# A random-feature attention whose query product is turned round: the state becomes the weights, 512 tokens are streamed, and the result is transposed back

## The chip, the cores and the metric

The kernel runs on one NeuronCore of one Trainium2 chip. The metric is the device time of one execution in microseconds (us), lower being better. Engines are named as in the profile: PE is TensorE (its matmuls; PEld its weight loads), DVE is VectorE, ACT is ScalarE, POOL is GpSimd, SP is SyncE, which issues DMAs. All arithmetic is f32, partly on a rounded form of it (fp32r, called "hi" where a "lo" remainder is added by a second pass).

## The reference

Token embedding with RMS norm, then one attention layer with positive random features, then a mixture of eight experts with one expert per token. The part that the change touches is this, for 8 batches of 512 tokens, 192 channels, 12 heads of 16, 44 random features per head:

```python
q1 = softmax_kernel_features(q, proj_mat, is_query=True)    # exp(x.P - |x|^2/2 - max) + 1e-4
k1 = softmax_kernel_features(k, proj_mat, is_query=False)
kv = jnp.einsum('bhnm,bhnd->bhmd', k1, v)                   # the state
ksum = jnp.sum(k1, axis=2)
z = 1.0 / jnp.einsum('bhnm,bhm->bhn', q1, ksum)
out = jnp.einsum('bhnm,bhmd->bhnd', q1, kv) * z[..., None]
out = jnp.transpose(out, (0, 2, 1, 3)).reshape(B, N, C)
return out @ W_proj + b_proj
```

The result is added to the embedding. Then come a layer norm, the router's logits, the argmax expert of each token, and relu(x Wi) Wo of that expert times its probability.

## The kernel before

Everything is written by hand for each engine: five instruction streams that meet at semaphores, so the order inside a stream is the order of execution, and a waiting instruction holds up all that stands behind it on its engine. There are three stages.

1. *Keys and state* (up to about 112 us). For each batch, `step_a` computes the key features and values, and `state` accumulates the state of all heads in PSUM. The state is transposed (`take_state` on ACT, `flip_state` on PE) and stored by `keep_s` on DVE in `s_all`. Twelve heads with 44 features make 528 feature rows. They are held as four groups of three heads (132 rows each): 128 rows of each group as one chunk, and the four left-over rows of each group together as a fifth chunk.

2. *Queries* (112 to about 249 us). `step_b` runs once per batch b and overlaps three batches. For batch b + 1, PE computes scores and values (`queries`), DVE takes maxima (`q_max`) and shifts (`q_shift`), ACT squares and copies (`q_rest`). For batch b, PE makes the five feature chunks (`features`, 512 tokens as columns), ACT takes their exponential into `eq` (five chunks of 128 rows by 512 tokens, L776), and POOL adds the small constant to them in three instructions (L609, semaphore `eps_r`: chunks 0 and 1, chunks 2 and 3, chunk 4). Then `attend` multiplies: each block of 128 tokens of `eq` is the weights, and the state `kv` (128 x 102 or 128 x 68 columns) is streamed, five matmuls per block, two blocks per `pair` (L1552). DVE divides by the sum (`normalise`, L1127 and L1128). PE transposes (`attn_t`), ACT copies to `at`, PE multiplies by the output weights (`project`, L1573), and DVE adds the residual (`row_sums`, L1138) and takes the row statistics (`row_stats`). For batch b - 1, DVE routes (`route`, `route_slot`, `gate`) and POOL sends the finished rows to their expert's place in DRAM by four indirect DMAs (`send`, L568).

3. *Experts* (from about 249 us). 39 tiles of 128 rows are loaded, normed, multiplied by the weights of their expert in pairs (`hidden`, L1663 and L1668, and L1693), and written out by indirect DMAs from POOL (L639).

The orders that the prediction follows, in step b of the middle of the loop:

- PE: `features` 0, 1; then four times `queries(b + 1)` and, three times, `features` 2 to 4; `attend(b, 0)` with `earlier(b - 1)`, the prefix sums for the routing, inside; `attend(b, 1)`; `attn_t(b, 0)`; `shift_t(b + 1)`; `attn_t(b, 1)`; `project(b, 0)`; `x_t(b + 2)`; `project(b, 1)`.
- DVE: `row_sums(b - 1, 1)`, maxima, `row_stats(b - 1, 1)`, `route(b - 1)` mixed with maxima, `q_shift(b + 1)`, `route_slot(b - 1)`, `normalise(b, 0)`, `gate(b - 1)`, `normalise(b, 1)`, `split_x(b + 2)`, `row_sums(b, 0)`, `row_stats(b, 0)`.
- POOL: eps on chunks 0 and 1, `row_tail(b - 1)` (waits for `ve` of DVE, L1075), eps on chunks 2 and 3, `scaled(b + 2)`, eps on chunk 4, `spread(b + 1)`, `send(b - 1)`, `add_constant(b + 1)`, and last a wait until the four sends have landed. `send` waits for `slot_r`, which `gate` increments at L1121:

```python
def gate(b, u):
    dve.wait_ge(pexp_r, b + 1)
    link(v.tensor_reduce(psm[:], pexp[:], AX.X, ALU.add))
    v.reciprocal(row[u][:, :, R_GATE], psm[:]).then_inc(slot_r, 1)
```

- ACT: five exponentials mixed with `q_rest(b + 1)`, `pexp` (the router's exponential of b - 1), the copies of `at[0]`, `sdt` (the transposed shift), the state scaled for b + 1 (`scale_state`), `at[1]`, `xt`.

## Time and profile before

| | us |
|---|---|
| median of 3 runs | 447.44 |
| lowest, highest | 441.37, 449.99 |
| the profiled execution, its own time | 440.63 |
| its span, first to last instruction | 438.8 |
| PE busy | 402.0 (92%) |
| DVE, ACT, POOL busy | 240.4, 189.1, 196.3 |
| granted TensorE clock, mean | 0.971 |

The rows further down come from the one profiled execution. "Busy" is time in which at least one instruction of the engine runs. A weight load (PEld) overlaps the matmul before it, and a matmul's recorded end is modelled. An f32 matmul shows as more than one record. In a timeline, a row is a start, a length, the engine, line and operation, and in square brackets the idle time in front of it with what ended it.

### The profile page before, as it was taken

The page shows a single profiled execution, that of the slowest core. Times are in us where ns is not written, and L with a number is a line of the kernel's source. Part 1 is how long each engine was busy: PE and PEld are TensorE (multiplying, and loading weights), DVE is VectorE, ACT ScalarE, POOL GpSimd, SP SyncE. Part 2 cuts the span into 40 slices and gives each one's busy share as a digit, 9 for nine tenths or more (in the row PEclk, how much of TensorE's full clock was granted, in tenths as well). Part 3 has the DMA queues.
Part 4 walks back from the last instruction along what each step waited for, and adds up shares of the span by engine and source line. Part 5 has one row for each costly group of instructions (what it writes and reads, how often), then busy time and mean ns, then how long its engine had stood idle before and what let it go on. Part 6 is the DMA issues. An engine that isn't in the chain of part 4 may idle for free.

```text
span 438.8 us, 10194 instructions
## 1 busy us (share of the span) xinstructions
PE 402.0 (92%) x3110; PEld 367.7 (84%) x3111; DVE 240.4 (55%) x806; ACT 189.1 (43%) x442; POOL 196.3 (45%) x228
## 2 busy tenths in 40 slices
PE   8798998988999999999998879999999999999970
PEld 7686777766798988988987879999999999999970
DVE  3569888976568678677678772333223322332210
ACT  4366667764644634534442324422432243234100
POOL 7758887544414755656546442122212221221220
PEclk9979999999999999999999989999999999999995
DMA  6883120000489400100100413111101111111000
GB/s 126 25 188 18 14 16 5 1 1 1 125 212 326 131 31 10 38 19 21 39 10 31 106 59 100 43 50 49 33 23 48 47 46 37 55 47 36 20 25 0
DMA packets 28993, 24.26 MB, mean 55 GB/s; under 512 B 3487, under 2 KB 27091, under 8 KB 28962
## 3 DMA queue, kind: packets, MB, share of 16 engines
q1 hardware_dynamic: 24530, 16.33, 13.8%
q0 software_dynamic: 4432, 7.55, 9.0%
q8 instruction: 15, 0.25, 0.3%
q14 instruction: 16, 0.13, 0.1%
HBM read 15.81 MB, written 8.74 MB: 56 GB/s over the span
## 4 chain that ended last, share of the span: by engine, by line
PE 69%; DVE 14%; POOL 5%; issue 4%; ACT 2%; DMA 2%; SPq 1%; DVEq 1%; POOLq 0%; ACTq 0%
PE psum L1693 17%; PE psum L1663 12%; PE psum L1668 7%; PE psum L1552 6%; PE psum L1370 5%; PE psum L1573 4%; PE psum L1371 4%; PE psum L1651 2%; POOL basin_all L497 2%; PE psum L1532 2%; PE psum L1534 2%; PE psum L1407 2%; PE psum L1533 2%; DVE rmax L989 2%; DVE cnt L1094 1%
## 5 line engine op out<-in xcount | busy, mean ns | idle before, releaser
L639 POOL DMA_INDIRECT out<-ev_flat,oidx x39 | 39.0, 1000 | 127.3 <-DVE ev_flat L1305 73.8
L1693 PE MATMUL psum<-w_all,s_flat 128*128 x468 | 79.3, 326 | 0.0
L1693 PEld LDWEIGHTS psum<-w_all,s_flat 128*128 128x128 f32 x468 | 75.6, 190 | 0.1
L825 ACT ACTIVATE s_flat<-psum 128x384 f32<-128x384 f32 x78 | 32.0, 496 | 98.5 <-PE psum L1668 98.5
L1305 DVE SCALAR_TENSOR_TENSOR ev_flat<-psum,ev_flat 128x192 f32<-128x192 f32 x39 | 16.3, 418 | 101.1 <-PE psum L1693 101.1
L1663 PE MATMUL psum<-ev_flat,wi_room 128*128 128x128 f32 x468 | 56.9, 279 | 2.9 <-ACT ev_flat L801 2.9
L1663 PEld LDWEIGHTS psum<-ev_flat,wi_room 128*128 128x128 f32 x468 | 55.9, 195 | 3.1 <-issue 3.1
L568 POOL DMA_INDIRECT slots<-row,slot x32 | 33.1, 1034 | 43.7 <-issue 33.8
L1552 PE MATMUL psum<-kv,features_sb 128*128 128x102 f32 (+1 forms) x320 | 41.2, 284 | 2.0 <-POOL features_sb L609 1.8
L1552 PEld LDWEIGHTS psum<-kv,features_sb 128*128 128x128 f32 x320 | 39.5, 199 | 3.5 <-POOL features_sb L609 1.8
L497 POOL DMA_INDIRECT basin_all<-in_L_tok_basin_coords,idx x32 | 31.0, 968 | 9.9 <-issue 8.4
L1037 DVE TENSOR_REDUCE smax<-psum 128x6 f32<-128x264 f32 x64 | 26.2, 428 | 14.5 <-PE psum L1371 13.5
L1668 PE MATMUL psum<-ev_flat,wi_room 64*128 64x128 f32 x468 | 31.8, 282 | 0.0
L776 ACT ACTIVATE features_sb<-psum 128x512 f32<-128x512 f32 x40 | 23.9, 598 | 15.8 <-PE psum L1534 12.2
L1668 PEld LDWEIGHTS psum<-ev_flat,wi_room 64*128 64x128 f32 x468 | 28.0, 189 | 2.5 <-issue 0.2
L1169 DVE COPY wi_room<-w_all 128x768 f32 x39 | 21.8, 560 | 13.5 <-issue 12.3
L1370 PE MATMUL psum<-f_b_hi,xt 128*128 128x264 f32 (+1 forms) x96 | 27.8, 315 | 1.0 <-ACT xt L735 0.8
L609 POOL TENSOR_SCALAR features_sb<-features_sb 128x1024 f32<-128x1024 f32 (+1 forms) x24 | 21.9, 912 | 13.9 <-ACT features_sb L776 7.9
L1371 PE MATMUL psum<-f_b_lo,xt 128*128 128x264 f32 (+1 forms) x96 | 28.1, 303 | 0.0
L809 ACT ACTIVATE wi_room<-w_all 128x384 f32 x39 | 20.4, 524 | 8.9 <-issue 5.6
L1573 PE MATMUL psum<-wp,at 97*128 97x200 f32 (+1 forms) x128 | 24.1, 332 | 0.0
L989 DVE TENSOR_REDUCE rmax<-psum 128x1 f32<-128x528 f32 x32 | 22.5, 702 | 2.2 <-PE psum L1371 2.1
(260 smaller groups left out, 803.9 us busy)
## 6 DMA issues: line engine op xcount, KB each, us to landing
w_all<-in_L_ffn_wo SPq DMA_DIRECT2D x8, 576.0 KB, 8.3
ev_flat<-slots SPq DMA_DIRECT2D x39, 102.0 KB, 2.0
w_all<-in_L_ffn_wi SPq DMA_DIRECT2D x16, 192.0 KB, 3.5
w_all<-in_L_ffn_wi SPq DMA_DIRECT2D x16, 96.0 KB, 3.6
slots<-blank SPq DMA_DIRECT2D x8, 102.0 KB, 2.3
slots<-blank SPq DMA_DIRECT2D x1, 714.0 KB, 6.0
out<-ev_flat,oidx POOLq DMA_INDIRECT x39, 2.3
basin_all<-in_L_tok_basin_coords,idx POOLq DMA_INDIRECT x32, 3.9
```

The costliest lines, as they stand in the source:

```text
L497: g.indirect_dma_start(out=basin_all[:, b, j, :], out_offset=None, in_=coords, in_offset=bass.IndirectOffsetOnAxis(ap=idx[:, b, j:j + 1], ...
L568: g.indirect_dma_start(out=slots, out_offset=bass.IndirectOffsetOnAxis(ap=slot[u][:, j:j + 1], axis=0), in_=row[u][:, j, :], in_offset=Non ...
L639: g.indirect_dma_start(out=out_rows, out_offset=bass.IndirectOffsetOnAxis(ap=oidx[u][:, 0:1], axis=0), in_=orow[u], in_offset=None, bounds ...
L825: a.activation(hid[u % 2][k].rearrange("p (g r) n -> p r g n", r=2)[:, r], bank(hb[k][r], DF // 2).rearrange("p (g n) -> p g n", n=P), ACT ...
L989: link(v.tensor_reduce(rmax[u][:, j:j + 1], psum[:, q:q + 2, 0:HALF], AX.XY, ALU.max))
L1370: mm(dst, lhsT=lhsT, rhs=f_hi[name][:, c0:c1], start=True, stop=False)
L1371: return mm(dst, lhsT=lhsT, rhs=f_lo[name][:, c0:c1], start=False, stop=True)
L1552: ins = mm(where, lhsT=eq[:, i, j * P:(j + 1) * P], rhs=weights, start=jj == 0 and i == 0, stop=jj == 1 and i == CH - 1, skip_group_check= ...
L1573: ins = mm(psum[:, (7, 5)[pair], jj * EXT:(jj + 1) * EXT], lhsT=at[pair][0:rows, (jj * 2 + k) * P:(jj * 2 + k + 1) * P], rhs=wp[0:rows, k, ...
L1663: mm(psum[:, hb[k][f % 2], f // 2 * P:(f // 2 + 1) * P], lhsT=wi_now[u][k][:, f * P:(f + 1) * P], rhs=xe[k][:, f % 2, :], start=f < 2, sto ...
L1668: ins = mm(psum[:, hb[k][f % 2], f // 2 * P:(f // 2 + 1) * P], lhsT=wi_now[u][k][r, DF + f // 2 * P:DF + (f // 2 + 1) * P], rhs=xe[k][r, 1 ...
L1693: ins = mm(bank(yb[k], D), lhsT=hid[u % 2][k][:, f, :], rhs=wo_all[:, bass.ds(e, 1), f, :].rearrange("p e n -> p (e n)"), start=f == 0, st ...
```

## The change

The query product is turned round. In `attend(b, u, k)` the weights are now 64 columns of `kv` (51 of a group's state, the rest zeros or neighbours that are not read), and the 512 tokens of `eq` are streamed. Groups 2k and 2k + 1 go to the two halves of the output rows of one PSUM bank. The left-over features of each group get a row block of 32 of their own (`left_row`), and are multiplied by a second pair of matmuls from 32 rows each. The result has state columns as rows and tokens as columns, so ACT copies it to the new buffer `num_t` (two copies of 128 x 512), and the new `by_token` on PE transposes it back in eight transposes of 128 x 128. `normalise` reads that form.

Orders change around it. `attend(b, 0)` waits for all three eps additions and for `row_sums` of the batch before. `features` 0 and 1 of the next batch move from the start of the step to behind `by_token`, with their exponentials; `shift_t` and `x_t` move ahead of `by_token`; both `attn_t` and both `project` come last. `split_x` on DVE moves ahead of `route_slot`. Outside of the query stage: `flip_state` transposes 128 columns for the left-over features where it took 8, `keep_s` does them in one instruction instead of two, `left_over` has four copies instead of eight, `kv` grows from 425 to 472 columns; `gate` of the last batch moves behind the tile table, with its exponential behind ACT's first relus; and in the expert stage POOL waits for the output DMA of four tiles back instead of one (`LAG`). Some PSUM banks change place, which is left out here.

```diff
-N_S = N_MAIN + NG * VC
+LEFT0 = N_MAIN + GV - VC
+MH = P // 2
+N_S = LEFT0 + (NG - 1) * VC - (GV - VC) + MH
...
-    return g % 2 * (P // 4) + g // 2 * LEFT
+    return g * (P // NG)
...
+        num_t = early("num_t", [P, 2, SEQ], F32, "B")
...
-        ROT, NPAIR = 8, -(-NT // 2)
+        ROT, NPAIR, LAG = 8, -(-NT // 2), 4
...
             pool.sem_inc(sent_r, 1)
-            pool.sem_inc(fin_r, ROT - 1)
+            pool.sem_inc(fin_r, ROT - LAG)
 
...
-                if has(t, -1, NT):
-                    pool.wait_ge(fin[(u - 1) % ROT], (h + (1 if u else 0)) * 16)
+                if has(t, -LAG, NT):
+                    pool.wait_ge(fin[(u - LAG) % ROT], (h + (1 if u >= LAG else 0)) * 16)
...
+                if isinstance(b, int) and b == 0:
+                    act.wait_ge(s_zero, 1)
                 by_group = PS[:, 0:2 * GF].rearrange("p (k f) -> p k f", k=2)
                 a.activation(s_t[:, 0:2 * P].rearrange("p (k f) -> p k f", k=2), by_group[:, :, 0:P], ACT.Copy)
-                a.activation(s_t[:, 2 * P:].rearrange("p (k m) -> p k m", k=2), by_group[:, :, P:GF], ACT.Copy).then_inc(st_ev, 1)
+                a.activation(s_t[:, 2 * P:].rearrange("p (k i c) -> p k i c", k=2, i=2)[:, :, :, 0:LEFT], bc(by_group[:, :, P:GF], 2, 2),
+                             ACT.Copy).then_inc(st_ev, 1)
 
...
+            def exponential(b, u, i):
+
+                act.wait_ge(fm_r, b * CH + (i + 1))
+                a.activation(eq[:, i, :], bank(3 + (CH * u + i) % 2), ACT.Exp).then_inc(fe_r, 1)
+
             def step_b(b, h, u):
                 more = has(b, 1)
                 n = first_t(b)
-                for i in range(CH):
-                    act.wait_ge(fm_r, b * CH + (i + 1))
-                    a.activation(eq[:, i, :], bank(3 + (CH * u + i) % 2), ACT.Exp).then_inc(fe_r, 1)
-                    if more and i == 1 and has(b, -1):
-                        act.wait_ge(h1_r, b * TPB)
-                    if more and 1 <= i < 4:
-                        q_rest(b + 1, 1 - u, i - 1)
-                if more:
-                    q_rest(b + 1, 1 - u, TPB - 1)
+                if more and has(b, -1):
+                    act.wait_ge(h1_r, b * TPB)
+                for j in range(TPB):
+                    if more:
+                        q_rest(b + 1, 1 - u, j)
+                    if j < 3:
+                        exponential(b, u, j + 2)
                 if has(b, -1):
 
                     act.wait_ge(dscl_r, b)
                     a.activation(pexp[:], dscl[:], ACT.Exp).then_inc(pexp_r, 1)
+                for k in range(2):
+                    act.wait_ge(xk_r, b * 2 + (k + 1))
+                    a.activation(num_t[:, k, :], bank((5, 7)[k]), ACT.Copy).then_inc(x_ev, 1)
+                    if more and k == 0:
+                        evacuate(n, sdt[0:2 * H, :], T3[0:2 * H, :])
+                if has(b, 2):
+                    evacuate(n + 1, xt[u], T)
+                if more:
+                    scale_state(b + 1, 1 - u)
+                    exponential(b + 1, 1 - u, 0)
+                    exponential(b + 1, 1 - u, 1)
+                n = n + (2 if has(b, 2) else 1 if more else 0)
                 evacuate(n, at[0][0:KC, :], T[0:KC, :])
-                if more:
-                    evacuate(n + 1, sdt[0:2 * H, :], T3[0:2 * H, :])
-                    scale_state(b + 1, 1 - u)
-                evacuate(n + 2 if more else n + 1, at[1][0:KC, :], T4[0:KC, :])
-                if has(b, 2):
-                    evacuate(n + 3, xt[u], T)
-
+                evacuate(n + 1, at[1][0:KC, :], bank(5)[0:KC, :])
+
...
-            act.wait_ge(dscl_r, NB)
-            a.activation(pexp[:], dscl[:], ACT.Exp).then_inc(pexp_r, 1)
...
+                    act.wait_ge(dscl_r, NB)
+                    a.activation(pexp[:], dscl[:], ACT.Exp).then_inc(pexp_r, 1)
...
-                n = 2 * LEFT
-                for i in range(2):
-                    r = slice(i * (P // 4), i * (P // 4) + n)
-                    src = PS[0:n, 2 * P + i * (P // 2) + (GH - 1) * VC:2 * P + i * (P // 2) + GV]
-                    ins = v.tensor_tensor(left(s_all[r, b, :]).rearrange("p (k i) v -> p k i v", k=2)[:, :, i, :], bc(src, 1, 2),
-                                          bc(mask4[r].rearrange("p (k i) -> p k i", k=2)[:, :, i], 2, VC), ALU.mult)
+                src = PS[:, 2 * P:3 * P].rearrange("p (i f) -> p i f", i=2)[:, :, (GH - 1) * VC:GV]
+                ins = v.tensor_tensor(left(s_all[:, b, :]).rearrange("p (k i) v -> p k i v", k=2), bc(src, 1, 2),
+                                      bc(mask4.rearrange("p (k i) -> p k i", k=2), 3, VC), ALU.mult)
                 ins.then_inc(s_free, 1)
 
...
-                link(v.reciprocal(zr[:, pair, :], ek4[:, :, HD]))
-                v.tensor_tensor(attn[pair][:].rearrange("p j (h d) -> p (j h) d", d=HD), ek4[:, :, 0:HD],
-                                bc(zr[:, pair, :], 2, HD), ALU.mult).then_inc(norm_r, 1)
+                ek4 = bank((5, 7)[pair]).rearrange("p (g c) -> p g c", c=MH)[:, :, 0:GV].rearrange("p g (h v) -> p g h v", v=VC)
+                by_head = zr[:, pair, :].rearrange("p (g h) -> p g h", h=GH)
+                link(v.reciprocal(by_head, ek4[:, :, :, HD]))
+                v.tensor_tensor(attn[pair][:].rearrange("p j (g h d) -> p (j g) h d", h=GH, d=HD), ek4[:, :, :, 0:HD],
+                                bc(by_head, 3, HD), ALU.mult).then_inc(norm_r, 1)
 
...
                     between()
                 if more:
                     q_shift(b + 1)
+                if has(b, 2):
+                    split_x(b + 2, u)
...
                     normalise(b, 1)
-                if has(b, 2):
...
-
...
             dve.wait_ge(table_r, 1)
...
                     nc.tensor.transpose(PS[:, k * P:(k + 1) * P], s_t[:, k * P:(k + 1) * P], ident)
-                nc.tensor.transpose(PS[0:2 * LEFT, 2 * P:3 * P], s_t[:, 2 * P:], ident).then_inc(st_r, 1)
...
-            def attend(b, u, pair):
-                if pair == 0:
+            def attend(b, u, k):
+
+                if k == 0:
                     pe.wait_ge(kvb_r, b + 1)
-                    pe.wait_ge(eps_r, b * 3 + 2)
-                for jj in range(2):
-                    j = 2 * pair + jj
-                    if j == 1 and has(b, -1):
-                        earlier(b - 1)
-                    for i in range(CH):
-                        where = psum[:, (5, 2)[pair], jj * H * VC:(jj + 1) * H * VC]
-                        c0 = min(i, 2) * GV
-                        r0 = i * 2 * GV if i < NG - 1 else N_MAIN - 2 * GV
-                        where, weights = ((where[:, c0:c0 + 2 * GV], kv[u][:, r0:r0 + 2 * GV]) if i < NG else
-                                          (where.rearrange("p (g v) -> p g v", g=NG)[:, :, (GH - 1) * VC:GV], kv[u][:, N_MAIN:N_S]))
-                        if j == 0 and i == CH - 1:
-                            pe.wait_ge(eps_r, b * 3 + 3)
-                        ins = mm(where, lhsT=eq[:, i, j * P:(j + 1) * P], rhs=weights, start=jj == 0 and i == 0,
-                                 stop=jj == 1 and i == CH - 1, skip_group_check=True)
-                ins.then_inc(ek_r, 1)
+                    pe.wait_ge(eps_r, b * 3 + 3)
+                    if has(b, -1):
+                        pe.wait_ge(h1_r, b * TPB)
+                dst = bank((5, 7)[k])
+                for i in range(2):
+                    g = 2 * k + i
+                    mm(dst[i * MH:(i + 1) * MH], lhsT=kv[u][:, g * 2 * GV:g * 2 * GV + MH], rhs=eq[:, g, :], start=True, stop=False)
+                for i in range(2):
+                    g = 2 * k + i
+                    r, c0 = slice(left_row(g), left_row(g) + P // NG), LEFT0 + g * VC - (GV - VC)
+                    ins = mm(dst[i * MH:(i + 1) * MH], lhsT=kv[u][r, c0:c0 + MH], rhs=eq[r, NG, :], start=False, stop=True)
+                ins.then_inc(xk_r, 1)
+
+            def by_token(b):
+
+                pe.wait_ge(x_ev, b * 2 + 2)
+                for pair in range(2):
+                    for jj in range(2):
+                        j = 2 * pair + jj
+                        for k in range(2):
+                            c0 = (2 * jj + k) * P
+                            ins = nc.tensor.transpose(psum[:, (5, 7)[pair], c0:c0 + P], num_t[:, k, j * P:(j + 1) * P], ident)
+                    ins.then_inc(ek_r, 1)
 
             def attn_t(b, pair):
                 pe.wait_ge(norm_r, b * 2 + (pair + 1))
-                dst = bank((6, 4)[pair])
+                dst = bank((6, 5)[pair])
                 for jj in range(2):
                     for k in range(2):
...
 
                 pe.wait_ge(t_ev, n)
-                if pair == 0:
...
                     for k in range(2):
...
             def step_b(b, h, u):
                 more = has(b, 1)
                 n = first_t(b)
-                pe.wait_ge(t_ev, n)
-                features(b, u, 0)
                 if isinstance(b, int) and b == NB - 1:
                     pe.wait_ge(carry_r, B1 + 1)
-                    pe.wait_ge(h1_r, (NB - 2) * TPB + 2)
                     mm(counts1, lhsT=ones[:], rhs=carry[:], start=True, stop=True).then_inc(total1_r, 1)
-                features(b, u, 1)
                 for j in range(TPB):
                     if more:
                         queries(b + 1, 1 - u, j)
                     if j < 3:
                         features(b, u, j + 2)
-                if not more:
-                    pe.wait_ge(h1_r, b * TPB)
                 attend(b, u, 0)
                 if more:
                     pe.wait_ge(qsq_r, b * TPB + 2 * TPB)
+                if has(b, -1):
+                    earlier(b - 1)
                 attend(b, u, 1)
-                attn_t(b, 0)
                 if more:
                     shift_t(b + 1)
-                attn_t(b, 1)
-                project(b, 0, n + 1)
                 if has(b, 2):
                     x_t(b + 2, u)
-                project(b, 1, n + 3 if more else n + 2)
-
+                by_token(b)
+                if more:
+                    pe.wait_ge(t_ev, n + 1)
+                    features(b + 1, 1 - u, 0)
+                    features(b + 1, 1 - u, 1)
+                if has(b, 2):
+                    pe.wait_ge(t_ev, n + 2)
+                attn_t(b, 0)
+                attn_t(b, 1)
+                n = n + (2 if has(b, 2) else 1 if more else 0)
+                project(b, 0, n + 1)
+                project(b, 1, n + 2)
+
+            pe.wait_ge(t_ev, first_t(0))
```

## Rows read from the trace of the kernel before

**Rows 1.** The page, part 1: busy us, share of the span and instructions of each engine.

```profile
PE 402.0 (92%) x3110; PEld 367.7 (84%) x3111; DVE 240.4 (55%) x806; ACT 189.1 (43%) x442; POOL 196.3 (45%) x228
```

**Rows 2.** The page, part 5: groups; busy us, mean ns of one, idle before.

```profile
L1552 PE MATMUL psum<-kv,features_sb 128*128 128x102 f32 (+1 forms) x320 | 41.2, 284 | 2.0 <-POOL features_sb L609 1.8
...
L776 ACT ACTIVATE features_sb<-psum 128x512 f32<-128x512 f32 x40 | 23.9, 598 | 15.8 <-PE psum L1534 12.2
```

**Rows 3.** Timeline of PE's weight loads, one batch from 197.9 us.

```profile
197.93 0.19 PEld L1532 LDWEIGHTS psum<-xt,f_b_hi 128*128 128x128 f32 x1
...
199.25 0.19 PEld L1370 LDWEIGHTS psum<-f_b_hi,xt 128*128 128x128 f32 x1
...
204.76 1.04 PEld L1552 LDWEIGHTS psum<-kv,features_sb 128*128 128x128 f32 x8
206.07 0.30 PEld L1552 LDWEIGHTS psum<-kv,features_sb 128*128 128x128 f32 x2 [0.27 <-POOL features_sb L609]
...
210.42 0.46 PEld L1561 LDWEIGHTS psum<-cst,attn 128*96 128x96 f32 x4
...
213.36 0.53 PEld L1504 LDWEIGHTS psum<-cst,split 128*128 128x128 f32 x4
213.86 1.32 PEld L1573 LDWEIGHTS psum<-wp,at 96*128 96x128 f32 x8
```

**Rows 4.** Timeline of POOL, from the first send to the last eps.

```profile
159.36 1.11 POOL L568 DMA_INDIRECT slots<-row,slot  x1 [4.47 <-issue]
...
166.53 1.05 POOL L609 TENSOR_SCALAR features_sb<-features_sb 128x1024 f32<-128x1024 f32 x1 [1.25 <-DMA slots<-row,slot]
167.69 1.05 POOL L601 TENSOR_TENSOR row<-ve,neg_half 128x4 f32<-128x4 f32 x1
...
170.11 0.61 POOL L559 TENSOR_TENSOR xs<-basin_all,scales 128x256 f32 x1
170.81 0.65 POOL L609 TENSOR_SCALAR features_sb<-features_sb 128x512 f32<-128x512 f32 x1
```

**Rows 5.** Timeline of all engines, from the products to the next send.

```profile
207.15 3.54 PE L1552 MATMUL psum<-kv,features_sb 128*128 128x102 f32 x30
...
208.98 0.30 DVE L1127 RECIPROCAL zr<-psum 128x24 f32<-128x24 f32 x1
...
210.00 0.18 DVE L1121 RECIPROCAL row<-psm 128x4 f32<-128x4 f32 x1
...
211.38 1.11 POOL L568 DMA_INDIRECT slots<-row,slot  x1 [4.53 <-issue]
```

**Rows 6.** Timeline of DVE, from `row_sums` to `ve`.

```profile
198.34 0.76 DVE L1138 SCALAR_TENSOR_TENSOR row<-h,ratio,psum 128x200 f32<-128x200 f32 x2
199.92 0.77 DVE L1037 TENSOR_REDUCE smax<-psum 128x6 f32<-128x264 f32 x2 [0.82 <-PE psum L1371]
...
202.01 0.16 DVE L1075 TENSOR_SCALAR ve<-row 128x4 f32<-128x4 f32 x1
```

**Rows 7.** Timeline of POOL: first and last eps on chunk 4, the last loop's first send.

```profile
119.47 0.62 POOL L609 TENSOR_SCALAR features_sb<-features_sb 128x512 f32<-128x512 f32 x1
...
228.42 1.11 POOL L568 DMA_INDIRECT slots<-row,slot  x1 [4.66 <-issue]
...
236.50 1.74 POOL L609 TENSOR_SCALAR features_sb<-features_sb 128x1024 f32<-128x1024 f32 x2 [0.36 <-ACT features_sb L776]
```

**Rows 8.** Timeline of PE: the state product of one batch, 64 output rows each.

```profile
88.84 2.02 PE L1407 MATMUL psum<-ek,vp 128*64 128x132 f32 x32
```

**Rows 9.** The chain that ended last, at the start of the experts.

```profile
256.06 0.23 ACT pexp L819
...
258.56 4.21 PE psum L1663 x24
```

**Rows 10.** Two windows of 2 us; PEclk is the granted clock's share of 2.4 GHz.

```profile
236.00:238.00 2.00, 0.72 (x5) 0.35 (x4) 1.86 (x6) 0.90 (x2) 1.56 (x3) 1.00 0.00 0
240.00:242.00 2.00, 2.00 (x12) 2.00 (x11) 1.76 (x14) 0.23 (x1) 0.00 (x0) 0.50 0.00 0
```

38 lines of the change are left out of this document (21 added, 17 removed).

## The prediction

> **What bounds the kernel now.** I read the page first: TensorE (PE) is busy for 92% of the span, POOL for less than half [rows 1]. That share is an average over three stages, and the change lies in the middle one, the query stage, so I went to that stage's timelines, engine by engine, and looked at one batch in each. The reader is to see three things in them.
>
> First, PE is nearly gap-free there. In the step that begins at 197.9 us it waits 0.27 us for POOL at the left-over features (206.07), and about 0.7 elsewhere, so that 16.2 us of its step are work; the step is 17.2 us, from the feature matmuls at 197.93 to the end of the projections of 1.30 us that start at 213.86 [rows 3].
>
> Second, the product that the change rewrites. `attend` makes 20 matmuls per batch and the page counts 320 records for 8 batches [rows 2]: 40 per batch, so an f32 matmul is two records. Thirty of them take 3.54 us from 207.15 [rows 5], 0.114 us each with the next group hard behind, 0.23 us per matmul of 102 columns, 4.6 us for all 20.
>
> Third, POOL, which looks idle on the page, goes round a closed loop. Call E the end of its last eps addition of a batch (`eps_r` 3), and G the end of `gate` on DVE, which releases `send`. From the first send record (159.36) POOL does four indirect DMAs and `add_constant`, waits until the four have landed, adds eps to groups 0 and 1 (166.53), does `row_tail` (167.69), eps again, `scaled` (170.11) and the last eps, which ends at 171.46: 12.1 us with no wait but the landing [rows 4]. In front of it stands the gap from G (210.18) to the first send record (211.38), 1.2 us here and 0.9 to 1.0 in other steps [rows 5]; I take 1.0. So G to the next E is 13.1 us. E to G is 4.2 us: the matmul that waited for E started at 206.07, and the reciprocal at 210.00 ends at 210.18 [rows 3, 5]. Together 17.3 us: the loop is as long as the step. It isn't slack that a longer E to G could use.
>
> **The change, part by part.** *Attention product.* Each `attend(k)` has a pair of matmuls over all 128 rows and a pair over 32 rows, each of 64 output rows and 512 columns. No 512-column f32 matmul is in the trace. The 200-column one of `project` takes two records of 0.163 (8 in 1.30 us) [rows 3], 1.63 ns a column; with the fixed part of some 0.04 us that the 102- and 200-column ones show between them, 512 columns are 0.87 us. Are two halves of the array used at once? The state product, also 64 output rows in alternate halves, has 32 records of 132 columns in 2.02 us, 0.056 us each, where 132 columns one after another at that rate would be 0.11 [rows 8]: yes. So a pair is 0.87 and an `attend(k)`, which I call A, 1.75 us: 3.5 for both against 4.6. Bounds: below 1.66 (the pure rate); above 2.6 if the 32-row pair goes one after the other, for which no row has the shape.
>
> The tiling switches between 128-row and 32-row tiles inside A, four times a batch; the trace has the state product follow full-width matmuls with no gap beyond 0.2 us, so I add nothing. The Trainium skill (TensorEngine Tiling (Array Packing), Key Properties) says that changing the tiling mode drains the engine. By that rule each switch would add about a matmul's tail, 0.3 us by rows 3 and 5, so some 1.2 us a batch, and the sum below would be 8 us longer.
>
> *Transposes back.* Eight at 0.125 (the four from 213.36 end their issue when the projections start at 213.86) [rows 3]: 1.0 us. PE's work thus goes from 4.6 to 4.5 us: nothing gained.
>
> *What is now between E and G.* Before, normalising batch b's first half needed only the ten products of its two token blocks, and most of `attend` lay behind it or beside it. Now `attend(0)` waits for all three eps, and `normalise(b, 0)`, which stands ahead of `gate(b - 1)` on DVE, waits for `by_token`, which waits for both copies out of PSUM. Step by step from E: PE's start 0.05; A; `earlier` four short records at 0.114, 0.45; A; `shift_t` 0.42 (four transposes, like the 0.46 from 210.42, less what overlaps) [rows 3] and the tail of its last matmul 0.27 (the products end at 210.69, when PE had begun its next weights at 210.42) [rows 3, 5]. ACT has `num_t` 0 long out, but the copy of `sdt` stands ahead of the second `num_t` copy in its program: two copies of 512 columns, 0.6 each as the exponentials have it [rows 2], and 0.07 of hand-overs; PE's four transposes of pair 0 with tail 0.05 + 0.5 + 0.27; `normalise` start to `gate` end 1.20 (208.98 to 210.18) [rows 5] and 0.04. Sum 4.5 + 2A = 8.0 us, against 4.2. `split_x`, moved ahead of `route_slot` (0.8 us of DVE), is hidden: DVE reaches `normalise` at about E + 2.6. `add_constant` grows from 425 to 472 columns, hidden in the wait for landing behind it [rows 4].
>
> So a full round is 8.0 + 13.1 = 21.1 us, against 17.3.
>
> *The other way round, over PE.* `by_token` starts at E + 6.0, ends 7.0; `features` 0 and 1 of the next batch take 1.3 (197.93 to 199.25) [rows 3], to 8.3; `attn_t(0)` to 8.75; `normalise(1)` is done at G + 0.95, so `attn_t(1)` ends at 9.4; ACT, behind two exponentials, copies `at` at 9.2 to 10.3; two projections of 1.30 [rows 3] end at E + 12.4, call it S'. PE then has queries and three features, 5.5 us (199.25 to 204.76) [rows 3], so it is ready at E + 18: about 3 us idle before POOL lets it go. DVE from `row_sums` (198.34) to `ve` (202.01) takes 3.67 us, of which 0.82 was waiting for features that are now ahead [rows 6]: `ve` at S' + 3.3, the power at + 3.5, and POOL from there to the last eps 3.77 (167.69 to 171.46) [rows 4]: S' + 7.3 = E + 19.7. So even without the sends the round would be over 19 us.
>
> **The sum.** The first E is at 120.09, the last at 238.24: 118.15 us for seven rounds [rows 7]. After: round 0 has no `earlier` and no send, so it goes by the second way, 19.3 (19.7 less 0.45); four of 21.1; one without `scaled`, 0.7 less (170.11 to 170.81) [rows 4], 20.4; in the last `row_tail` stands behind the eps, first send record to E 9.82 (228.42 to 238.24) [rows 7] + 1.0 + 8.0 = 18.8. Sum 142.9: +24.8. Behind the last E: two A, copies and `by_token` against 20 products that ran mostly at half clock [rows 10], about +0.6. Table of the last batch: ACT's first relu waited behind `pexp` at 256.06 until PE could start the second pair at 258.56 [rows 9]; without it 1.8 us sooner, of which 1 is given back, since the rows of tile 7 land no earlier: -0.8. The state stage's DVE instructions, three per batch to two, and four copies fewer once: -0.3. `LAG` frees POOL, which is idle in the expert stage: 0. Together +24.3 on 440.6, the profiled execution's own time: 465. That execution lies 7 us under the median of 447.4; I add 3 for that and for what the clock may cost now and then: **468 us**.
>
> **Rivals.** *The clock falls in most rounds.* In step 7 PE was busy for only 0.72 of the two us from 236, and from 240 to 242 was granted 0.50 of its clock, the lower level of 1.2 GHz; the low stretch lasted some 3 us [rows 10]. The idle time before `attend` is now some 3 us in every round. A half-clock stretch of 3.3 us costs 1.65 at most, and it lies between E and G: seven times 1.65 is 11.6, 476 us. For it: the one row; against it: PE is dense in the queries ahead. 0.25.
>
> *The 32-row pairs, or the mode switches, cost their full price.* A is 2.6: 1.7 us a round, 12 in all, 477 us. The state product speaks against, nothing in the trace has 32 rows. A drain at each change of tiling, the rule of the Trainium skill named above, would be most of such a price. 0.13.
>
> *Other side: the new order pays.* PE's order fills each wait: features stand before `attn_t`, both projections come together. If nothing but PE set the step, its 16.2 us of work would replace 17.3, over seven steps 7.7 us less, and 0.8 less in the tail: 432 us. It decides once G to E takes under 8.2 us (16.2 less 8.0). Four sends and the landing alone, 159.36 to 166.53, are 7.2 [rows 4], and eps, power, eps and eps follow. Only if the landing wait shrank or the sends' records overstate POOL. 0.11.
>
> *It fits:* E to G is less than I think (DVE or ACT already late before), and the round stays near 17.5: 442 us. 0.09.
>
> **How the numbers follow.** My forecast, POOL's round at 21 us with the clock mostly high, has 0.42: 457 to 471. With the clock rival and the costly pairs the slow cases hold 0.80 and reach to 484. The cases below 445 are left out, 0.20. Range 452 to 484. Two per cent is about what a measurement of this kernel can tell from no change: slower 0.80, within 2% 0.10, faster 0.10.
>
> **What would show it.** In the changed profile: eps end to eps end 21 us in steps 2 to 5; PE's idle before the first `attend` matmul, released by POOL's eps, 2 to 3 us; `gate` end 8 us behind E; four pairs of 512-column matmuls in 3.5 us; eight transposes in 1.0; PE's busy share in the stage near 77%. I am wrong if the sends no longer stand between `gate` and the next eps, if the step stays at 17 us, or if `attend` takes well over 2 us each.

## The result and the profile after

| us | before | after |
|---|---|---|
| median of 4 runs | 444.79 | 479.64 |
| lowest, highest | 441.37, 449.99 | 476.79, 481.46 |
| the profiled execution, its own time | 440.63 | 480.17 |
| its span | 438.8 | 478.3 |

The ratio is 1.079, 95% interval [1.071, 1.086]: slower, as forecast, and inside the range of 452 to 484, but 12 us above the 468 that I gave. (Ratios leave disturbed executions out, so they need not be the quotient of two medians.) The page of the changed kernel, parts 1 and 5, stands against [rows 1, 2]:

```profile
PE 424.7 (89%) x2982; PEld 352.9 (74%) x2983; DVE 240.8 (50%) x794; ACT 196.7 (41%) x458; POOL 196.7 (41%) x229
...
L572 POOL DMA_INDIRECT slots<-row,slot x32 | 32.7, 1021 | 78.2 <-issue 58.0
...
L1563 PE MATMUL psum<-features_sb,kv 128*64 128x512 f32 x64 | 18.5, 656 | 10.8 <-issue 5.6
```

PE is busy 22.7 us longer than before, yet its share fell, and no other engine's rose: it is mostly waiting that grew. POOL's sends show it: 78.2 us of idle time stand in front of them, where the page of the kernel before has 43.7:

```profile
L568 POOL DMA_INDIRECT slots<-row,slot x32 | 33.1, 1034 | 43.7 <-issue 33.8
```

The timeline of POOL over one round, from the last eps of one batch over the first send to the last eps of the next (answers to [rows 4]):

```profile
211.69 0.65 POOL L613 TENSOR_SCALAR features_sb<-features_sb 128x512 f32<-128x512 f32 x1
...
221.51 1.11 POOL L572 DMA_INDIRECT slots<-row,slot  x1 [8.33 <-issue]
...
226.45 1.21 POOL L587 TENSOR_TENSOR kv<-kv,ev_flat 128x472 f32<-128x472 f32 x1
228.25 1.05 POOL L613 TENSOR_SCALAR features_sb<-features_sb 128x1024 f32<-128x1024 f32 x1 [0.59 <-DMA slots<-row,slot]
229.41 1.05 POOL L605 TENSOR_TENSOR row<-ve,neg_half 128x4 f32<-128x4 f32 x1
...
232.53 0.65 POOL L613 TENSOR_SCALAR features_sb<-features_sb 128x512 f32<-128x512 f32 x1
```

The eps before this ended at 212.34 (E), this one at 233.18: a round of 20.84 us. Between them, PE of the same round (answers to [rows 3, 5]):

```profile
212.39 1.08 PE L1563 MATMUL psum<-features_sb,kv 128*64 128x512 f32 x4 [1.04 <-POOL features_sb L613]
213.40 1.07 PE L1567 MATMUL psum<-features_sb,kv 32*64 32x512 f32 x4
214.41 0.39 PE L1606 MATMUL psum<-cnt,cst 128*128 128x8 f32 x2
214.65 0.37 PE L1607 MATMUL psum<-carry,ones 128*128 128x8 f32 x2
214.95 1.08 PE L1563 MATMUL psum<-features_sb,kv 128*64 128x512 f32 x4
215.96 1.07 PE L1567 MATMUL psum<-features_sb,kv 32*64 32x512 f32 x4
...
218.73 1.09 PE L1578 MATMUL psum<-cst,num_t 128*128 128x128 f32 x8 [0.72 <-ACT num_t L799]
```

The two other engines that stand between E and the gate, first ACT's timeline:

```profile
217.61 0.59 ACT L742 ACTIVATE sdt<-psum 24x512 fp32r<-24x512 f32 x1 [1.58 <-PE psum L1539]
218.10 0.57 ACT L799 ACTIVATE num_t<-psum 128x512 f32<-128x512 f32 x1
```

and then DVE's:

```profile
219.42 0.31 DVE L1143 RECIPROCAL zr<-psum 128x24 f32<-128x24 f32 x1 [3.38 <-PE psum L1578]
219.76 0.56 DVE L1144 TENSOR_TENSOR attn<-psum,zr 128x384 f32<-128x384 f32 x1
220.24 0.17 DVE L1135 TENSOR_REDUCE psm<-pexp 128x4 f32<-128x32 f32 x1
220.44 0.18 DVE L1136 RECIPROCAL row<-psm 128x4 f32<-128x4 f32 x1
```

The whole loop can be read off these: E 212.34, products to 216.96, second `num_t` copy out at 218.67 because `sdt` is ahead of it, transposes, `normalise`, `gate` done at 220.62 (G), first send 0.9 later. E to G is 8.3 us, where it was 4.2; G to the next E is 12.6.

Cut at the first and the last E, each execution has three parts. "First E" and "last E" are POOL's eps on chunk 4 of batches 0 and 7, as in [rows 7]; the last two rows are the first and the third experiment below.

| profiled execution | start to first E | seven rounds | last E to end | span |
|---|---|---|---|---|
| before | 120.1 | 118.15 | 200.6 | 438.8 |
| after | 129.5 | 142.76 | 206.0 | 478.3 |
| after, gate first | 123.3 | 138.95 | 204.2 | 466.4 |
| after, 9 matmuls at the start | 120.6 | 142.69 | 205.95 | 469.2 |

So 24.6 us came in the rounds, 9.4 ahead of them and 5.4 behind. The first of these I had forecast (24.8), the others not.

**The 9.4 us at the start.** PE's timeline of the kernel before, two of its first products (and two later ones, for the end):

```profile
4.26 0.56 PE L1324 MATMUL psum<-pw,inv_d 96*96 96x72 f32 x4 [0.25 <-DVE pw L864]
...
8.60 1.45 PE L1356 MATMUL psum<-wqkv,gt 96*128 96x384 f32 x4
...
249.99 2.92 PE L1663 MATMUL psum<-ev_flat,wi_room 128*128 128x128 f32 x24 [0.78 <-ACT ev_flat L801]
...
418.98 6.12 PE L1693 MATMUL psum<-w_all,s_flat 128*128 x36
```

and the two products in the changed one:

```profile
4.41 0.91 PE L1339 MATMUL psum<-pw,inv_d 96*96 96x72 f32 x4 [0.39 <-DVE pw L883]
...
11.96 2.77 PE L1371 MATMUL psum<-wqkv,gt 96*128 96x384 f32 x4
```

The same 384-column products take 1.45 us in one and 2.77 in the other. POOL's first power, which waits for what follows from them, starts at 18.61 before; in POOL's timeline of the changed kernel it is 6.5 us later:

```profile
25.13 1.73 POOL L509 TENSOR_TENSOR scales<-pow_in,neg_half 128x8 f32<-128x8 f32 x1 [6.54 <-DVE pow_in L916]
```

The granted clock stands at 1.00 in the windows from 2 to 18 us in both kernels, so that column does not show it; the durations do. The other 2.9 of the 9.4 us are lost later in the state stage, where this execution has two stretches at a clock of 0.50 (48 to 50 us and 106 to 109) that the one of before does not have; what each of them costs was not traced.

**The 5.4 us at the end.** PE's timeline from the last step on:

```profile
272.37 1.43 PE L1563 MATMUL psum<-features_sb,kv 128*64 128x512 f32 x4 [3.18 <-issue]
...
276.58 1.98 PE L1563 MATMUL psum<-features_sb,kv 128*64 128x512 f32 x4
...
290.02 2.25 PE L1693 MATMUL psum<-ev_flat,wi_room 128*128 128x128 f32 x18 [0.78 <-ACT ev_flat L820]
...
313.02 0.66 PE L1681 MATMUL psum<-cst,ev_flat 128*128 128x128 f32 x4 [3.62 <-DVE ev_flat L1177]
...
461.19 6.12 PE L1723 MATMUL psum<-w_all,s_flat 128*128 x36
```

and windows of 2 us over the same step (columns as in [rows 10]):

```profile
270.00:272.00 2.00, 0.00 (x0) 0.00 (x0) 1.86 (x5) 0.00 (x0) 1.84 (x3) 1.00 0.00 0
272.00:274.00 2.00, 1.63 (x6) 0.50 (x8) 1.79 (x10) 0.00 (x0) 1.47 (x3) 0.74 0.00 0
274.00:276.00 2.00, 2.00 (x6) 0.39 (x4) 1.31 (x10) 0.41 (x2) 0.00 (x0) 0.50 0.00 0
...
284.00:286.00 2.00, 2.00 (x9) 1.61 (x8) 1.09 (x3) 1.11 (x2) 1.30 (x2) 0.50 0.07 21
```

In the last step there are no queries of a next batch, so PE has nothing between the early features and `attend(7)`: 3.18 us idle, then a granted clock of 0.50 for some 13.6 us, from 273 to between 286 and 287. In the kernel before it was 0.50 for some 3.4 us there [rows 10]. The first `hidden` of the experts starts 17.8 us behind the last E, where it was 11.75 (238.24 to 249.99). Against these 6.0 us stand 2.7 at the far end: from the end of PE's last product to the end of the span it is 11.0 us now (467.3 to 478.3) and was 13.7 (425.1 to 438.8). The rest, about 2 us, lies in the first expert tiles: the second pair starts 6.2 us behind the first instead of 8.6 (258.56 less 249.99) [rows 9], but PE then waits 3.62 us for the rows of tile 7 at 313.02 and 0.67 more behind it.

### The profile page after: what moved, and what is told of

Same layout as the page of the kernel before. It is cut to its first block, busy times and chain, and to the rows that moved or that the text cites. A ratio compares the mean times of both kernels' runs of the same rounds, so it can differ in the third digit from the quotient of the medians.

```text
span 478.3 us, 9943 instructions
## 1 busy us (share of the span) xinstructions
PE 424.7 (89%) x2982; PEld 352.9 (74%) x2983; DVE 240.8 (50%) x794; ACT 196.7 (41%) x458; POOL 196.7 (41%) x229
## 3 DMA queue, kind: packets, MB, share of 16 engines
q1 hardware_dynamic: 24530, 16.33, 12.4%
## 4 chain that ended last, share of the span: by engine, by line
PE 47%; issue 2%; ACT 2%; DVE 1%; DMA 1%; POOLq 0%; SPq 0%; DVEq 0%; ACTq 0%; POOL 0%
PE psum L1723 16%; PE psum L1693 10%; PE psum L1698 6%; PE psum L1596 2%; PE psum L1681 2%; PE psum L1567 2%; PE psum L1563 2%; PE psum L1578 1%; DMA slots<-row,slot 1%; PE psum L1549 1%; PE psum L1385 1%; PE psum L1551 1%; PE psum L1550 1%; PE psum L1386 1%; ACT num_t L799 0%
## 5 line engine op out<-in xcount | busy, mean ns | idle before, releaser
L643 POOL DMA_INDIRECT out<-ev_flat,oidx x39 | 37.9, 972 | 124.7 <-DVE ev_flat L1320 89.1
L1723 PE MATMUL psum<-w_all,s_flat 128*128 x468 | 80.9, 331 | 0.7 <-issue 0.7
L1723 PEld LDWEIGHTS psum<-w_all,s_flat 128*128 128x128 f32 x468 | 77.1, 193 | 1.0 <-issue 0.9
L572 POOL DMA_INDIRECT slots<-row,slot x32 | 32.7, 1021 | 78.2 <-issue 58.0
L1693 PE MATMUL psum<-ev_flat,wi_room 128*128 128x128 f32 x468 | 55.6, 275 | 1.2 <-ACT ev_flat L820 1.2
L1693 PEld LDWEIGHTS psum<-ev_flat,wi_room 128*128 128x128 f32 x468 | 54.7, 192 | 1.4 <-issue 1.4
L1385 PE MATMUL psum<-f_b_hi,xt 128*128 128x264 f32 (+1 forms) x96 | 30.9, 346 | 3.5 <-DVE smax L1052 2.3
L1185 DVE COPY wi_room<-w_all 128x768 f32 x39 | 22.0, 565 | 20.9 <-issue 20.7
L1563 PE MATMUL psum<-features_sb,kv 128*64 128x512 f32 x64 | 18.5, 656 | 10.8 <-issue 5.6
L747 ACT ACTIVATE h<-psum 128x200 f32<-128x200 f32 x32 | 10.8, 337 | 37.6 <-DVE row L1154 23.8
L1385 PEld LDWEIGHTS psum<-f_b_hi,xt 128*128 128x128 f32 x96 | 18.0, 187 | 11.1 <-DVE smax L1052 9.2
L1596 PE MATMUL psum<-wp,at 97*128 97x200 f32 (+1 forms) x128 | 24.5, 344 | 1.7 <-ACT at L742 1.7
L1596 PEld LDWEIGHTS psum<-wp,at 97*128 97x128 f32 (+1 forms) x128 | 22.2, 195 | 3.5 <-ACT at L742 3.5
```

The costliest lines, as they stand in the source:

```text
L572: g.indirect_dma_start(out=slots, out_offset=bass.IndirectOffsetOnAxis(ap=slot[u][:, j:j + 1], axis=0), in_=row[u][:, j, :], in_offset=Non ...
L643: g.indirect_dma_start(out=out_rows, out_offset=bass.IndirectOffsetOnAxis(ap=oidx[u][:, 0:1], axis=0), in_=orow[u], in_offset=None, bounds ...
L1385: mm(dst, lhsT=lhsT, rhs=f_hi[name][:, c0:c1], start=True, stop=False)
L1563: mm(dst[i * MH:(i + 1) * MH], lhsT=kv[u][:, g * 2 * GV:g * 2 * GV + MH], rhs=eq[:, g, :], start=True, stop=False)
L1596: ins = mm(psum[:, (7, 5)[pair], jj * EXT:(jj + 1) * EXT], lhsT=at[pair][0:rows, (jj * 2 + k) * P:(jj * 2 + k + 1) * P], rhs=wp[0:rows, k, ...
L1693: mm(psum[:, hb[k][f % 2], f // 2 * P:(f // 2 + 1) * P], lhsT=wi_now[u][k][:, f * P:(f + 1) * P], rhs=xe[k][:, f % 2, :], start=f < 2, sto ...
```

## The experiments

The theory: POOL's closed loop sets the round, the change lengthens its stretch E to G, and two other things add what the sum missed, a slow start and a slow last step. The rivals: PE's product or its mode switches set the round; the start belongs to the change; the end is the moved `gate` or `LAG`. All diffs are against the changed kernel unless told otherwise; the kernel before ran beside them with a median of 450.07 to 450.08 us. "Rounds" is always the sum of the seven in the profiled execution.

**1. Gate ahead of both halves of `normalise`.**

```diff
-                    normalise(b, 0)
                     if prior:
                         gate(b - 1, 1 - u)
+                    normalise(b, 0)
```

> The changed kernel with one edit on DVE: gate(b - 1) stands ahead of normalise(b, 0) in every step, so the release of POOL's four sends no longer waits for the product, its two copies and the transposes. My theory (POOL's closed loop sets the round): from the last eps to the gate drops from 8.3 us to about 4, POOL's own loop to some 16.7 us, and the round falls from 20.9 us to what the second way round allows, 19.0 to 19.8 (product, copies, transposes, projections, row statistics, ve, POOL's power and last two eps). Over six rounds that is 7 to 11 us less: 470 us. The first send record should follow the eps by about 5 us instead of 9.2. Rival 1 (PE's work in its new order sets the round, POOL only follows): the round stays at 20.9 and the time at 479 to 480. Rival 2 (the sends were all that was wrong): the round returns to 17.5, 458 us.

Median 471.66 (468.19 to 476.94). Rounds 138.95, the third to fifth 20.9, 20.4 and 20.3, not the 19.0 to 19.8 I expected. (Its first power is at 18.93; the 2.7 us by which its first E is later than in kernel 3 are lost further on in the state stage, which I didn't trace.) The sends start 4.9 us behind E (184.46 to 189.37) instead of 9.2, yet only 0.5 us a round comes of it, since POOL then stands at `row_tail`. Its timeline:

```profile
196.08 1.04 POOL L613 TENSOR_SCALAR features_sb<-features_sb 128x1024 f32<-128x1024 f32 x1 [0.56 <-DMA slots<-row,slot]
201.14 1.05 POOL L605 TENSOR_TENSOR row<-ve,neg_half 128x4 f32<-128x4 f32 x1 [4.01 <-DVE ve L1090]
```

So the second way of the prediction, over PE's projections and DVE's `ve`, is real and nearly as long as the first: 20.4 us, where I had worked out 19.7.

**2. The second `num_t` copy ahead of `sdt`.**

```diff
-                    if more and k == 0:
-                        evacuate(n, sdt[0:2 * H, :], T3[0:2 * H, :])
+                if more:
+                    evacuate(n, sdt[0:2 * H, :], T3[0:2 * H, :])
```

> The changed kernel with one edit on ACT: the second copy of the product out of PSUM (num_t) stands ahead of the copy of sdt, instead of behind it. In the profile of the changed kernel ACT sits idle until PE's shift_t is done and copies sdt first, so the transposes start about 1.2 us later than the second product would allow. Theory (everything between last eps and gate lies in POOL's loop): transposes start 1.1 us sooner, each of the six full rounds is 1.0 to 1.2 us shorter (19.8 instead of 20.9), the time about 6 to 7 us less, 473. Rival (PE sets the round and hides the copies): no change, within 1 us.

Median 472.43 (464.16 to 475.01); the profiled execution is one that started late (first power at 26.93), but its rounds stand apart from that: 136.84, 0.85 less per round, where I had expected 1.0 to 1.2. The copy lies on both ways, so both get shorter.

**3. Nine matmuls at the start instead of six.**

```diff
-            keep_warm(6)
+            keep_warm(9)
```

> The changed kernel with nine matmuls on constants at PE's very start instead of six, and nothing else. In the profiled execution of the changed kernel PE's matmuls from 4.4 to 20 us came at half rate (four of the first product in 0.91 us, 0.56 in the profile of before), and POOL's first power was 6.5 us later than before. Theory A (the clock at the start depends on a small gap ahead of the first real matmul, which the change made longer): with the gap filled the clock is high from 4 us on, POOL's first power comes at about 19 us instead of 25, and the time is 6 us less, 473. Theory B (that part is chance from one execution to the next, and shows in some executions of before as well, whose times spread over 8 us): the start varies as before, and the median stays within 3 us of 479.

Median 472.71 (471.05 to 473.82), 6.9 less than the changed kernel had in the executions measured before it. First power at 18.55, first E at 120.56, rounds 142.69, as above: only the start moved. The last step still ran at half clock, with the same 3.18 us of idle time ahead of it. The kernels 5 to 7 and 10 to 12 are built on this one.

**4. The kernel before, with its gate behind the second half of `normalise`.** This lengthens E to G with nothing else changed.

```diff
-                    if prior:
-                        gate(b - 1, 1 - u)
                     normalise(b, 1)
+                    if prior:
+                        gate(b - 1, 1 - u)
```

> The kernel before with one edit on DVE: gate(b - 1) stands behind normalise(b, 1) instead of between the two, in steps 1 to 6. Nothing of the product is changed. The second half's products end at 210.69 in the profile, so gate ends about 1.8 us later than now (212.0 instead of 210.18). Theory (POOL's loop from last eps over gate and sends back to last eps was already as long as the step): every full round grows by 1.5 to 1.8 us, from 17.3 to about 19, and the time by 8 to 11 us, to about 454. Rival (PE's 92 per cent busy share is what sets the time, POOL's sends have slack): no change, within 2 us.

Median 460.06 (455.13 to 463.93), against 450.08. Rounds 128.98, 10.8 more than before, as expected in sum, but not evenly: one after another they grew by 0.0, 2.1, 3.7, 0.7, 0.9, 0.7 and 2.8 us. The three in a row that ran at a clock of 1.00 and in which POOL waited for nothing but the landing are the fourth to the sixth. There the gate ends 5.5 us behind E (178.06 to 183.60) where it was 4.2, and of these 1.3 us 0.7 to 0.9 come back in the round; the rest goes into shorter waits of POOL (0.69 us at 191.26, where it was 1.25 in [rows 4] and together 1.36 in the same round of the kernel before, 183.24 and 185.02). So POOL's loop had little slack, though not none. DVE's timeline shows the gate behind the second half:

```profile
182.73 0.56 DVE L1128 TENSOR_TENSOR attn<-psum,zr 128x384 f32<-128x384 f32 x1
183.21 0.18 DVE L1120 TENSOR_REDUCE psm<-pexp 128x4 f32<-128x32 f32 x1
183.42 0.18 DVE L1121 RECIPROCAL row<-psm 128x4 f32<-128x4 f32 x1
```

The two longest rounds have another cause beside it. In PE's timeline the first products of `attend` now wait for POOL's eps, where [rows 3] have no wait (204.76):

```profile
155.61 1.14 PE L1552 MATMUL psum<-kv,features_sb 128*128 128x102 f32 x8 [1.82 <-POOL features_sb L609]
...
231.25 1.30 PE L1552 MATMUL psum<-kv,features_sb 128*128 128x102 f32 x10 [1.10 <-POOL features_sb L609]
```

Behind both waits the granted clock fell to 0.50, for some 6.8 us in the third round and 3.4 us in the last, as this window shows (columns as in [rows 10]):

```profile
160.00:162.00 2.00, 2.00 (x12) 2.00 (x11) 0.52 (x1) 0.00 (x0) 0.00 (x0) 0.50 0.00 0
```

The products between E and the gate ran in these stretches, and the first send of the third round came 9.0 us behind E instead of 6.4. In the second round, at a clock of 1.00, POOL also waited 1.71 us for ACT's exponentials (152.09); why they were late was not traced. So of the 10.8 us only about 0.8 a round can be put down to the loop itself, and that the sum met the expectation is luck.

**5. Both ways shortened at once:** nine matmuls, gate first, copy order, and `row_tail` behind the last eps in every step.

```diff
-                    if n == (2 if isinstance(b, int) and b == NB - 1 else 0) and has(b, -1):
+                    if n == 2 and has(b, -1):
```

> The changed kernel with the nine matmuls at the start, gate ahead of normalise, the second num_t copy ahead of sdt, and, new, POOL's row_tail behind the last eps in every step instead of behind the first. In e1_gate_first the sends came 4 us sooner, but the round fell only from 20.9 to 20.4 us, because POOL then waited 4.0 us for ve in row_tail with two eps additions behind it. Theory (two loops of nearly one length over POOL: one over gate and sends, one over ve and the power): with both cut, the last eps is no longer late, and PE's own round is left, which e1 puts at 20.4 less 1.0 of waiting less 1.0 by the copy order: 18.4 us. Time about 458 (six rounds of 2.5 us less than e3_warm_start's 472.7). Rival (some other wait, of PE for ACT's copies for example, already holds the round at 19.5 or more): 465 or more.

Median 459.44 (454.57 to 462.97), ratio to before 1.025 [1.012, 1.039]. Rounds 130.64, the third to fifth 19.6, 19.2 and 19.0, not the 18.4 I expected. POOL now waits 3.40 us for ACT's exponentials:

```profile
209.63 1.05 POOL L613 TENSOR_SCALAR features_sb<-features_sb 128x1024 f32<-128x1024 f32 x1 [0.60 <-DMA slots<-row,slot]
214.09 1.06 POOL L613 TENSOR_SCALAR features_sb<-features_sb 128x1024 f32<-128x1024 f32 x1 [3.40 <-ACT features_sb L781]
```

A third way takes over, through the late `features` on PE and their exponentials: PE is busy for 121.7 of these 130.64 us. By its rounds the new order stays behind the old one (118.15) even with both of its longer ways cut.

**6. Twelve matmuls on ones ahead of the last `attend`**, in PE's idle time.

```diff
+                if not more:
+                    keep_warm(12, 0)
                 attend(b, u, 0)
```

> The changed kernel with the nine matmuls at the start, and twelve matmuls on constants into an unused PSUM bank ahead of the last batch's attend, where PE otherwise idles 3.2 us. In the changed kernel's last step the granted clock is 0.50 from 273 to 286 us. Theory (the idle stretch makes the clock fall, and the last step then runs at 1.2 GHz): the clock stays at 1.00, products, transposes and projections of the last step take half, 5 to 6 us less than e3_warm_start, 467. Rival (the last step's length comes from the order of waits, DVE's tables and DMAs, and the clock is beside it): within 1.5 us of 472.7.

Median 468.04 (465.66 to 475.95), ratio 1.042 [1.032, 1.051]. The clock stands at 1.00 in every 2 us window from 260 to 278, the first `hidden` starts 12.75 us behind the last E, and the part behind the last E is 201.6 us instead of 205.95, 4.3 less. The windows that were at 0.50 to 0.51 in kernel 3:

```profile
264.00:266.00 2.00, 1.63 (x8) 0.42 (x8) 1.79 (x10) 0.00 (x0) 1.47 (x3) 1.00 0.00 0
...
268.00:270.00 2.00, 1.30 (x8) 0.42 (x8) 0.28 (x2) 0.90 (x2) 0.00 (x0) 1.00 0.00 0
```

**7. The last batch's gate and exponential put back where they were before.**

```diff
+            act.wait_ge(dscl_r, NB)
+            a.activation(pexp[:], dscl[:], ACT.Exp).then_inc(pexp_r, 1)
...
-                    act.wait_ge(dscl_r, NB)
-                    a.activation(pexp[:], dscl[:], ACT.Exp).then_inc(pexp_r, 1)
...
+            gate(NB - 1, (NB - 1) % 2)
...
-            gate(NB - 1, (NB - 1) % 2)
```

> The changed kernel with the nine matmuls at the start and one part of the change undone: gate of the last batch stands ahead of the tile table again, and its exponential ahead of ACT's first relus. In the changed kernel the second pair of tiles starts 2.3 us sooner after the first than before (6.2 against 8.6 us), but PE then waits 3.6 us at 313 us for the normed rows of tile 7, whose last rows POOL sends only behind gate. Theory (the move gives 2.3 us and takes 4 or more back): undone it is 1 to 3 us faster than e3_warm_start, 470 to 471.5. Rival (the move pays): 1 to 2 us slower, 474.

Median 474.9 (470.76 to 477.07), profiled span 468.9 against 469.2. The expectation missed: between 470.8 and 477.1 nothing can be told from kernel 3's 471.1 to 473.8. The wait that the move takes away did come back, as this kernel's chain shows (compare [rows 9]):

```profile
288.31 0.23 ACT pexp L838
...
290.80 4.14 PE psum L1693 x24
```

but in the changed kernel PE loses as much at tile 7. The saving I had counted is nothing that a run shows.

**8. The kernel before with nine matmuls at the start** (the edit of 3).

> The kernel before with nine matmuls on constants at PE's very start instead of six. Theory (a start at half clock comes by chance in executions of both kernels and costs 6 to 7 us; nine matmuls close the gap, as e3_warm_start's times of 471.1 to 473.8 suggest): the times lose their upper half, median 441 to 443 with a spread of under 3 us, against 441.9 to 452.9 for the kernel before. Rival (the change alone has the bad start): the same spread and median as the kernel before.

Median 443.14 (442.17 to 445.62), ratio 0.988 [0.981, 0.995]: too little to call it faster at 2%. Against the 450.08 of the kernel before beside it that is 6.9 us less, as in experiment 3, but against the 444.79 of the first measurement 1.7. The times of the kernel before lie between 441 and 448 us or above 449; beside experiments 8 and 9 16 of 24 are in the upper group, and all four of this kernel are in the lower. That the upper group is the late start is likely and not shown, since the kernel before has only one profiled execution, with the early start. That the late start is not of the change is shown by experiment 9.

**9. The kernel before with all that seemed to help:** nine matmuls, gate first, six matmuls ahead of the last `attend`, `LAG` of 4 and the moved last gate.

> A try to beat both kernels: the kernel before, its attention product unchanged, with nine matmuls at the start, gate ahead of normalise in every step, six matmuls on constants ahead of the last batch's product, and two parts of the change that lie outside of the product: the wait for the output DMA of four tiles back (LAG), and the last batch's gate behind the tile table with its exponential behind ACT's first relus. Theory: start as in e8 (443.1); POOL's loop gains 1.2 us of slack, so the round falls to what PE needs, from 17.3 to about 17.0 (1 to 2 us in all); the last step keeps its clock (1 to 2 us); the end is 2.4 us shorter: 437 to 439 us. Rival (each of these is hidden by something else in the old order): 442 to 443, as e8.

Median of 13 executions 443.52 (440.39 to 452.55), ratio 0.996 [0.990, 1.001]: no gain over kernel 8, against my 437 to 439. The rounds are 118.16, those of before: the first send comes 4.2 us behind E (181.07 to 185.30) instead of 5.1, and nothing is gained. Its trace shows why. PE is busy for 67.31 of the 69.00 us of the third to sixth round (67.24 of 68.87 before), and hardly waits for E any more:

```profile
198.46 0.44 PE L1550 MATMUL psum<-kv,features_sb 128*128 128x68 f32 x2 [0.16 <-POOL features_sb L609]
```

PE's own work, 16.8 us a round, is almost as long as POOL's loop in the kernel before. And the profiled execution of this kernel, whose product is the old one, started late (first power at 26.52, first E at 129.85) in spite of the nine matmuls; 4 of the 13 executions took over 450 us.

**10. The left-over features left out:** the 32-row pairs are not computed, so the result lacks 4 of 44 features.

```diff
-                    mm(dst[...], lhsT=kv[u][:, ...], rhs=eq[:, g, :], start=True, stop=False)
-                for i in range(2):
-                    ...
-                    ins = mm(dst[...], lhsT=kv[u][r, c0:c0 + MH], rhs=eq[r, NG, :], start=False, stop=True)
+                    ins = mm(dst[...], lhsT=kv[u][:, ...], rhs=eq[:, g, :], start=True, stop=True)
```

> The changed kernel with the nine matmuls at the start; the two pairs of 32-row matmuls in attend are left out, so the left-over features are missing from the attention's result. In the profile of the changed kernel each pair takes 1.0 us. Theory (the product lies whole in POOL's loop between last eps and gate): every round with a send is 2.0 us shorter, 18.9 instead of 20.9, the eps to first send record 7.2 instead of 9.2, and the time about 12 us less, 460. Rival (the second loop over ve holds the round): 20.4 at least, 3 us less, 469 to 470.

Median of 2 456.31, span 452.9. Rounds 130.07, 12.6 less than kernel 3, 1.8 each: the two pairs of 1.0 us lie on the path nearly in full. PE is busy for only 108.9 of these 130.07 us, so it is not PE's work that sets this round. The part behind the last E is 201.2.

**11. The left-over pairs over all 128 rows**, so that the product keeps to one tiling. Its result takes in rows that belong to other groups, and is wrong for that.

```diff
-                    ins = mm(dst[...], lhsT=kv[u][r, c0:c0 + MH], rhs=eq[r, NG, :], start=False, stop=True)
+                    ins = mm(dst[...], lhsT=kv[u][:, c0:c0 + MH], rhs=eq[:, NG, :], start=False, stop=True)
```

> The changed kernel with the nine matmuls at the start; the left-over pairs read all 128 rows instead of 32, so PE keeps to one tiling (128 rows by 64 columns) through the whole product, and the result takes in rows that belong to other groups. I had costed a pair at 0.87 us, the profile shows 1.0 for both kinds. Theory (the rule of the Trainium skill, TensorEngine Tiling, Key Properties, that a change of tiling mode drains the engine, is where the 0.13 comes from): the pairs come down to 0.87 to 0.9 us and the round to about 20.4. Rival (0.13 is in the 512-column f32 matmul itself, two halves side by side, and no switch costs anything): pairs at 1.0 us, round 20.9, time 472 to 473 as e3_warm_start.

Median of 2 466.78, rounds 140.60, 0.3 less per round. PE's timeline:

```profile
204.73 1.08 PE L1563 MATMUL psum<-features_sb,kv 128*64 128x512 f32 x4 [1.01 <-POOL features_sb L613]
205.64 1.03 PE L1567 MATMUL psum<-features_sb,kv 128*64 128x512 f32 x4
206.60 0.39 PE L1606 MATMUL psum<-cnt,cst 128*128 128x8 f32 x2
```

From start to start a pair takes 0.91 and 0.96 here, against 1.01 and 1.01 in the changed kernel: one `attend` 1.87 instead of 2.02 us. So a batch gains 0.3 us, 0.07 for each of the four switches between 128-row and 32-row tiles that I had counted, a quarter of a drain as I had priced it. They are not alike: 0.10 is gained at the change into the 32-row tiles, which is gone here, and 0.05 behind the second pair, where a change of tiling is left (128x64 to 128x128). The rest of the gain of this kernel is in its last step, where the clock was at 0.50 only for some 3.4 us, from 264 to between 267 and 268, and not for 13.6: 202.1 us from the last E to the end.

**12. `LAG` back to 1.**

```diff
-        ROT, NPAIR, LAG = 8, -(-NT // 2), 4
+        ROT, NPAIR, LAG = 8, -(-NT // 2), 1
```

> The changed kernel with the nine matmuls at the start, and LAG back at 1: POOL waits for the output DMA of the tile before, as in the kernel before. Theory (POOL is idle in the expert stage, and only the last three outputs, which come closer together than one output's 3.2 us round trip, can feel it): the time from PE's last matmul to the end of the span grows from 11.0 to 13.4 us or more and nothing else moves, 475. Rival (it also delays the rows in the stage): 478 or more; or it does nothing: 472.7.

Median 479.37 (473.18 to 482.95). PE's last product, of the timeline of PE, and POOL's last issue, of that of POOL:

```profile
454.83 5.85 PE L1723 MATMUL psum<-w_all,s_flat 128*128 x35
...
464.73 0.97 POOL L643 DMA_INDIRECT out<-ev_flat,oidx  x1 [2.08 <-DMA out<-ev_flat,oidx]
```

From the end of the one to the end of the span (474.4) it is 13.7 us again, where the changed kernel has 11.0: waiting for the tile before costs 2.7 us at the end. The span is 5.2 longer than kernel 3's; the other 2.5 lie ahead of PE's last product, in an execution whose clock stayed at 0.50 three us longer, and I did not separate them.

## Why the prediction came out as it did

- **POOL's loop sets the round of the changed kernel: right.** At a clock of 1.00 PE was busy for 123.0 of the 142.76 us, 17.6 a round, so its work does not make a round of 20.4. Taking 2.0 us out of E to G took 1.8 off the round (experiment 10), the order of the copies 0.85 (experiment 2), and freeing the sends altogether brought the round down to the second way and no further (experiment 1).
- **The size of the rounds: right in sum, with luck.** 142.76 us against 142.9. E to G was 8.3, not 8.0, since a pair of 512-column products takes 1.01 us and not 0.87, four times 0.14; 0.26 of it came back in the copies and transposes behind. G to E was 12.6, not 13.1: the wait for the sends' landing fell to 0.59 from 1.25. The four full rounds were together 0.6 shorter than forecast (83.8 against 84.4), and the first, which goes by the second way, 0.6 longer (19.9 against 19.3). The 0.87 was the rate of the 200-column product, 1.63 ns a column, with 0.04 added for a fixed part that the two rows don't show: a line through the 102- and 200-column products has 0.99 ns a column and would have given 0.63. The pairs of one tiling (experiment 11) measured 0.94 on average, so the rate was the better guide.
- **"It isn't slack": too strong for the kernel before.** The forecast read POOL's loop in one round. In the next of the same trace, which is as long (17.34 us), POOL waits for ACT (0.63 us) and then for `ve`:

```profile
185.02 1.05 POOL L601 TENSOR_TENSOR row<-ve,neg_half 128x4 f32<-128x4 f32 x1 [0.73 <-DVE ve L1075]
```

  POOL's loop over the gate, the way over `ve` and PE's own work were all of nearly one length there: a longer E to G cost 0.7 to 0.9 of the 1.3 us put in (experiment 4), a shorter one gave nothing (experiment 9). The forecast came through this unharmed because the 4.1 us that the change adds are well above such margins.
- **The tiling switches, added at nothing: nearly right.** 0.07 us each on average, 2.1 us in all over the rounds. The Trainium skill (TensorEngine Tiling (Array Packing), Key Properties) says that changing the tiling mode drains the engine. The trace agrees that a switch costs something, with those 0.07 us, and not with the 0.3 at which I had priced the drain.
- **The second way, E + 19.7: mis-sized,** 20.4 (experiment 1). There the projections ended at E + 12.8 instead of 12.4, and the power began 3.9 us behind them (201.14) instead of 3.5. In the changed kernel they ended about where I had them (212.34 + 12.7), but PE took 7.1 us from there to the end of queries and features instead of 5.5, with gaps inside that [rows 3] don't have, the largest a wait of 0.53 us for DVE's `smax`. That is why PE's idle time ahead of `attend` was 1.04 us and not 3, and PE's share of the rounds 86% (123.0 of 142.76) and not 77%. With both ways at 20 to 21 us, the loop over the sends could not be repaired alone.
- **The clock rival, 0.25: wrong in its place, right in its kind.** The clock was 1.00 through all seven rounds, where PE's idle time was about 1 us at a time. It fell in the eighth, last step, behind 3.18 us of idle time, and cost 4.3 us there (experiment 6). The forecast's term "+0.6 behind the last E", which took the half-clock stretch of [rows 10] as the measure, is a step that failed: the low stretch grew from some 3.4 us to 13.6, and the part behind the last E by 5.4. That the rival was not idle is shown by the kernel before with its gate last, where the clock did fall inside two rounds (experiment 4).
- **Table of the last batch, -0.8: wrong.** No gain can be measured (experiment 7).
- **`LAG` at nothing: wrong in the other direction.** I looked at POOL's idle time in the expert stage; it is the last tiles that gain, 2.7 us at the end.
- **The start: not in the forecast at all.** It is a matter of the execution and not of the change, since a kernel with the old product has it too (experiment 9): of the 14 profiled ones 3 have the late first power (25.1 to 26.9 against 18.5 to 19.0), two of them among five kernels with six matmuls, one among nine with nine. The execution of before on which I made the sum had the early start and the one of after the late one. My "+3" for the distance between such an execution and the median was too little: the changed kernel's median lies 8.6 us above the 471.05 of kernel 3's profiled execution. With the 6.1 us by which the sum for an early start fell short (below), less the 3, that makes the 12 us between forecast and median.
- Like with like, both started early, the change costs 30.4 us (469.2 less 438.8): 24.5 in the rounds, 0.5 ahead, 5.4 behind. By medians it is 29.6 (472.71 less 443.14). The forecast had 24.3.

Open is what makes an execution start at half rate: the granted clock is recorded as 1.00 there, and nine matmuls made it rarer in the few executions seen without ruling it out.

## What to carry to other kernels

Before moving work, look for closed loops in the timelines: if the work from one event to its next occurrence, on an engine that looks half idle, adds up to the step, then most of every us put into that loop is paid in every round, however much room the share of busy time shows. When one way round gets longer, work out the second and third as well, since an edit that mends the first only uncovers them, and taking time out of a loop pays only down to the next of them. Look at every round and not at the sum: in experiment 4 the sum met the forecast while single rounds grew by anything from 0.0 to 3.7 us, for different reasons. And compare executions part by part from fixed events, so that a late start or a slow stretch of one execution isn't taken for the change.

## What was unexpected in the hardware

- Products at half rate with the granted clock recorded as 1.00: 2.77 us for what took 1.45, up to about 20 us after the start, in 3 of 14 profiled executions.
- The length of PE's idle time alone does not tell whether the clock falls. Waits of about 1 us, once a round, left it at 1.00 through the seven rounds of the changed kernel and of kernels 1 and 3. A wait of 1.10 us in experiment 4 (231.25) was followed by 0.50 for some 3.4 us, and one of 1.82 us (155.61) by 0.50 for 6.8. 3.18 us of idle time was followed by 0.50 for 13.6 us in one kernel and, with 3.19 us in the same place, by 0.50 for some 3.4 us in another (experiment 11). Twelve matmuls of no use in the gap kept it at 1.00 and gave 4.3 us.
- Two 64-column f32 products of 512 columns side by side in the two halves take 0.94 us on average, four records about 0.23 us apart; the 32-row pair took the same 1.01 us as the 128-row pair beside it.
